# Experts' affine norm moved to the row copies, tile tables in pieces, no values in the second attention block

### What is the reference?

```python
# first block, x: (16, 128, 1024)
g = group_norm(x)
q, k, v = feat(wq @ g), feat(wk @ g), wv @ g          # feat = elu + 1, 8 heads
x = x + (k v^T) q / max(q . sum(k), 1e-6)

# second block, t: (16, 1024, 128) tokens
u = layer_norm(t)
q, k, v = split(u @ W_qkv + b_qkv)
q, k = q - mean(q), k - mean(k)
k2 = l2_normalize(k*k / (sum(k*k) + 1e-7), axis=tokens)
q2 = l2_normalize(q*q / (sum(q*q) + 1e-7), axis=channels)
t2 = q2 @ (k2^T @ v) / sqrt(1024)                     # per image
t = t + (v + t2) @ W_out + b_out

# third block, per token
xn = layer_norm(t); top two of softmax(t @ Wr + br)
y_e = gelu((xn * ln_g[e] + ln_b[e]) @ W1[e] + b1[e]) @ W2[e] + b2[e]
t = t + w1 * y_first + w2 * y_second
```

### Which lines change?

Second block: values are no longer made per token. TensorE makes keys alone (128 columns, one step for eight tiles), sums the products of normalised squared keys and normalised tokens with a column of ones beside them, transposes that sum, and multiplies it with the product of value and output weights; the value bias enters through the column of ones. The keys' norm has its own small copy on VectorE. ScalarE normalises the tokens of the router ahead of the squares of all keys. Experts: gain and shift of the norm are applied where ScalarE copies the transposed rows of a tile, and the scaling of the weights and the product of weights and shift, both early in the loop, are left out. The tile tables are built in smaller pieces between more turns and tiles.

```diff
 
-            def b_key_value(half):
-                def step(n, h, p):
-                    if half:
-                        pe.wait_ge(bkv_sb, 2 * n + 1)
-                    else:
-                        pe.wait_ge(q2_ready, n + 1)
-                    for j in range(HALF):
-                        t = half * HALF + j
-                        if j % 2 == 0:
-                            bias(PB[:, j * 2 * P:(j + 2) * 2 * P], kv_bias3)
-                        last = mm(PB[:, j * 2 * P:(j + 1) * 2 * P], UT[:, t * P:(t + 1) * P], wkc[:, P:3 * P],
-                                  start=False, stop=(j % 2 == 1))
-                    last.then_inc(bkv_psum, 1)
-                return step
+            def b_key(n, h, p):
+                pe.wait_ge(q2_ready, n + 1)
+                for j in range(2):
+                    bias(PB[:, j * 512:(j + 1) * 512], k_bias3)
...
             def b_kv_sums(n, h, p):
                 pe.wait_ge(k2n, n + 1)
-                pe.wait_ge(bkv_sb, 2 * n + 2)
+                pe.wait_ge(u_ready, n + 1)
                 if some(n):
                     pe.wait_ge(kvo_ready, n)
                 for t in range(TILES):
-                    last = mm(PSB[:, 0:P], KV[:, t, P:2 * P], K2N[:, t, :], start=(t == 0), stop=(t == TILES - 1))
-                last.then_inc(kvt_psum, 1)
+                    last = mm(PSB[:, 0:P + 1], K2N[:, t, :], U[:, t, 0:P + 1], start=(t == 0), stop=(t == TILES - 1))
+                last.then_inc(s2_psum, 1)
 
             def b_key_norm(n, h, p):
                 pe.wait_ge(k4_sums, n + 1)
-                if some(n):
-                    pe.wait_ge(kvt_sb, n)
-                mm(PSB[:, P:P + 1], k4s, ones[:, 0:1]).then_inc(kn_psum, 1)
+                pe.wait_ge(ut_ready, 2 * n + 2)
+                mm(PU[:, 0:1], k4s, ones[:, 0:1]).then_inc(kn_psum, 1)
+
+            def b_sums_turned(n, h, p):
+                pe.wait_ge(s2_sb, n + 1)
+                turn(PSB[:, 0:P], S2[:, 0:P]).then_inc(s2t_psum, 1)
 
             def b_kv_out(n, h, p):
-                pe.wait_ge(kvt_sb, n + 1)
-                mm(PSB[:, 0:P], KVT[:, 0:P], W["wout"]).then_inc(kvo_psum, 1)
+                pe.wait_ge(s2t_sb, n + 1)
+                mm(PSB[:, 0:P], S2T, wvo[:, :]).then_inc(kvo_psum, 1)
 
             def b_output(n, h, p):
...
                     a_group_mean(*im[0])
                 if im[0]:
                     a_group_var(*im[0])
-                if im[2]:
-                    b_key_value(1)(*im[2])
                 if im[3]:
                     c_transpose(0)(*im[3])
                 if im[2]:
...
                     c_transpose(1)(*im[3])
                 if im[2]:
                     b_key_norm(*im[2])
+                if im[2]:
+                    b_sums_turned(*im[2])
                 if im[0]:
                     a_key_value(0)(*im[0])
                 if im[2]:
...
                 if im[0]:
                     a_attend(0)(*im[0])
                 if im[1]:
-                    b_key_value(0)(*im[1])
-
-            def before(i):
-                if i == 3:
-                    pe.wait_ge(b1_ready, 1)
-                if i == 1:
-                    pe.wait_ge(ffn_in, 48)
-                    for e in range(EXPERTS):
-                        for c in range(CHUNKS):
-                            k = e * CHUNKS + c
-                            last = mm(PC[:, k:k + 1], w1_all[:, e, c * P:(c + 1) * P], W["ln_bT"][:, e:e + 1])
-                    last.then_inc(lnb_psum, 1)
...
+                    b_key(*im[1])
...
 
-            def b_key_value(half):
-                def step(n, h, p):
-                    act.wait_ge(bkv_psum, 2 * n + half + 1)
-                    if some(n):
-                        act.wait_ge(k2_inv, 2 * n)
-                    if some(n):
-                        act.wait_ge(kvt_psum, n)
-                    if some(n):
-                        act.wait_ge(k4, n)
-                    for j in range(HALF):
-                        t = half * HALF + j
-                        act_of(K2[:, t, :], PB[:, j * 2 * P:j * 2 * P + P], ACT.Square, accum_out=k2s[:, t:t + 1])
-                    act_of(KV[:, half * HALF:(half + 1) * HALF, P:2 * P], tiles(PB, HALF)[:, :, P:2 * P], ACT.Copy
-                           ).then_inc(bkv_sb, 1)
-                return step
+            def b_key(n, h, p):
+                act.wait_ge(bk_psum, n + 1)
+                if some(n):
+                    act.wait_ge(k2_inv, 2 * n)
+                if some(n):
+                    act.wait_ge(s2_psum, n)
+                if some(n):
+                    act.wait_ge(k4, n)
+                for t in range(TILES):
+                    last = act_of(K2[:, t, :], PB[:, t * P:(t + 1) * P], ACT.Square, accum_out=k2s[:, t:t + 1])
+                last.then_inc(bk_sb, 1)
...
-                act.wait_ge(kvt_psum, n + 1)
-                act.wait_ge(kn_psum, n + 1)
+            def b_kv_sums(n, h, p):
+                act.wait_ge(s2_psum, n + 1)
+                if some(n):
+                    act.wait_ge(s2t_psum, n)
+                if some(n):
+                    act.wait_ge(kvo_ready, n)
+                act_of(S2[:, 0:P + 1], PSB[:, 0:P + 1], ACT.Copy).then_inc(s2_sb, 1)
+
+            def b_sums_turned(n, h, p):
+                act.wait_ge(s2t_psum, n + 1)
                 if some(n):
                     act.wait_ge(kvo_psum, n)
-                if some(n):
-                    act.wait_ge(kn_rt, n)
-                act_of(KVT[:, 0:P + 1], PSB[:, 0:P + 1], ACT.Copy).then_inc(kvt_sb, 1)
+                act_of(S2T, PSB[:, 0:P], ACT.Copy).then_inc(s2t_sb, 1)
 
             def c_normalise(n, h, p):
...
             def turn_body(im):
                 if im[3]:
                     b_query_norm(*im[3])
-                if im[3]:
-                    b_key_value(0)(*im[3])
                 if im[4]:
                     c_normalise(*im[4])
                 if im[3]:
-                    b_key_value(1)(*im[3])
+                    b_key(*im[3])
                 if im[5]:
                     c_weight_exp(*im[5])
                 if im[4]:
                     b_key_fourth(*im[3])
                 if im[1]:
                     a_query(*im[1])
+                if im[3]:
+                    b_kv_sums(*im[3])
                 if im[4]:
                     c_transpose(1)(*im[4])
                 if im[3]:
-                    b_kv_out(*im[3])
+                    b_sums_turned(*im[3])
                 if im[3]:
                     b_query_turned(*im[3])
...
                 if im[2]:
                     b_query(*im[2])
 
-            def before(i):
-                if i == 2:
-                    act.wait_ge(lnb_psum, 1)
-                    for e in range(EXPERTS):
-                        last = act_of(w1_all[:, e, :], w1_all[:, e, :], ACT.Copy, scale=W["ln_gT"][:, e:e + 1])
-                    last.then_inc(w1_scaled, 1)
-
-            turns(act, turn_body, IMAGES + 3, before)
+            turns(act, turn_body, IMAGES + 3)
 
...
                     act.wait_ge(h_psum, CHUNKS * (t - 1))
-                act_of(XT[q % 2], PX, ACT.Copy).then_inc(xt_ready, 1)
+                act.wait_ge(affine_ready, t + 1)
+                affine = AFC[q % AFF_RING]
+                act_of(XT[q % 2], PX, ACT.Identity, bias=affine[:, CHUNKS + 1:AFF], scale=affine[:, CHUNKS:CHUNKS + 1]
...
+            def b_norm_stats(n, h, p):
+                dv.wait_ge(t_l0, 2 * n + 2)
+                apart(dv)
+                for t in range(TILES):
+                    last = v.bn_stats(bsB[:, t, :], t_tile(n, t))
+                last.then_inc(lnb_bs, 1)
+
             def b_norm(n, h, p):
-                dv.wait_ge(t_l0, 2 * n + 2)
-                norm_stats(n, bsB, mvB, lnb_bs, lnb_mv)
+                dv.wait_ge(lnb_bs, n + 1)
+                apart(dv)
+                for t in range(TILES):
+                    last = v.bn_aggr(mvB[:, t, :], bsB[:, t, :])
+                last.then_inc(lnb_mv, 1)
+                dv.wait_ge(lnb_mv, n + 1)
                 if some(n):
                     dv.wait_ge(lnb_r, n)
...
-                dv.wait_ge(kn_inv, 2 * n + 1)
+                dv.wait_ge(kn_inv, 3 * n + 1)
                 v.reciprocal(nri, nr).then_inc(kn_inv, 1)
-                dv.wait_ge(kn_inv, 2 * n + 2)
+                dv.wait_ge(kn_inv, 3 * n + 2)
+                dv.wait_ge(s2_sb, n + 1)
+                v.tensor_scalar(KB, bvo[:, :], S2[:, P:P + 1], nri, ALU.mult, ALU.mult).then_inc(kn_inv, 1)
+                dv.wait_ge(kn_inv, 3 * n + 3)
                 dv.wait_ge(kvo_psum, n + 1)
                 if some(n):
                     dv.wait_ge(p2_psum, n)
-                v.tensor_scalar(KVO, PSB[:, 0:P], nri, None, ALU.mult).then_inc(kvo_ready, 1)
+                v.scalar_tensor_tensor(KVO, PSB[:, 0:P], nri, KB, ALU.mult, ALU.add).then_inc(kvo_ready, 1)
 
             def b_output(n, h, p):
...
                 if im[2]:
                     b_key_norm(*im[2])
```

(148 more changed lines are left out.)

72 lines of the change are left out of this document (34 added, 38 removed).

### What does the profiler show before the change?

How to read it: one execution, slowest core, us unless ns; L and a number is a source line. 1 busy time by engine, 2 the same in 40 slices (tenths; PEclk the granted TensorE clock), 3 DMA queues, 4 the chain that set the end, 5 groups by cost and what they waited for, 6 DMA issues and landing times.

```text
span 1170.0 us, 26843 instructions
## 1 busy us (share of the span) xinstructions
PE 1042.0 (89%) x6730; PEld 906.9 (78%) x6731; DVE 650.4 (56%) x2561; ACT 723.3 (62%) x2142; POOL 662.8 (57%) x612
## 2 busy tenths in 40 slices
PE   4778998889999888998769899999999999999990
PEld 2746777777777776777648889999999999999990
DVE  5336787878878787877745622222222222227765
ACT  1256777677677777767545455555555555558883
POOL 0012267776876677786646556666665555555551
PEclk8579999999999999999958899999999999999995
DMA  7001012211222121111021222322222222256755
GB/s 296 5 32 37 37 65 65 69 50 48 73 73 64 61 71 55 47 49 36 31 61 42 64 72 82 119 80 79 79 82 73 72 71 71 69 175 234 276 199 226
DMA packets 50441, 102.05 MB, mean 87 GB/s; under 512 B 12461, under 2 KB 30903, under 8 KB 50129
## 3 DMA queue, kind: packets, MB, share of 16 engines
q1 hardware_dynamic: 31104, 58.93, 16.0%
q0 software_dynamic: 16832, 34.12, 8.4%
q10 hardware_dynamic: 2448, 8.39, 1.8%
HBM read 57.70 MB, written 44.60 MB: 87 GB/s over the span
## 4 chain that ended last, share of the span: by engine, by line
PE 69%; DVE 13%; issue 6%; ACT 4%; POOL 2%; DVEq 1%; DMA 0%; POOLq 0%; ACTq 0%; SPq 0%
PE psum L444 65%; ACT arena L756 4%; PE psum L447 4%; DVE arena L1166 2%; POOL slots_dram L1589 1%; DVE arena L1195 1%; DVE arena L1126 1%; POOL arena L1550 1%; DVE arena L1523 1%; DVE arena L1171 1%; DVE t_all L1230 1%; DVE mi L1280 1%; DVE arena L1514 0%; DVE arena L1139 0%; DVE arena L1275 0%
## 5 line engine op out<-in xcount | busy, mean ns | idle before, releaser
L756 ACT ACTIVATE arena<-psum 128x128 f32<-128x128 f32 (+4 forms) x647 | 272.8, 455 | 348.2 <-PE psum L447 230.8
L444 PE MATMUL psum<-arena 128*128 128x256 f32 (+3 forms) x2104 | 417.6, 337 | 19.4 <-DVE arena L1140 8.5
L1632 POOL DMA_INDIRECT y_dram<-arena x270 | 272.2, 1008 | 198.6 <-issue 112.7
L444 PEld LDWEIGHTS psum<-arena 128*128 128x128 f32 x2104 | 338.5, 197 | 54.7 <-issue 12.4
L1589 POOL DMA_INDIRECT slots_dram<-xn,pos x256 | 259.3, 1013 | 78.6 <-issue 78.6
L444 PEld LDWEIGHTS psum<-w_all,arena 128*128 128x128 f32 x2160 | 263.4, 193 | 7.4 <-issue 0.4
L444 PE MATMUL psum<-w_all,arena 128*128 x2160 | 264.0, 276 | 0.0
L756 ACT ACTIVATE arena<-psum,arena 128x256 f32<-128x256 f32 x540 | 235.3, 474 | 12.3 <-PE psum L444 8.1
L1475 DVE TENSOR_TENSOR arena<-psum,b_all 128x256 f32<-128x256 f32 x135 | 57.3, 425 | 254.3 <-PE psum L444 252.9
L1550 POOL TENSOR_TENSOR arena<-arena,m_half 128x1 f32<-128x1 f32 (+2 forms) x48 | 94.6, 1971 | 139.2 <-DVE arena L1114 104.4
L444 PE MATMUL psum<-wkc,arena 128*128 128x256 f32 (+1 forms) x512 | 115.0, 360 | 0.0
(11 more groups left out here) (167 smaller groups left out, 1000.8 us busy)
## 6 DMA issues: line engine op xcount, KB each, us to landing
arena<-slots_dram SPq DMA_DIRECT2D x135, 132.0 KB, 2.1
arena<-y_dram SPq DMA_DIRECT2D x30, 512.0 KB, 4.5
arena<-in_x SPq DMA_DIRECT2D x16, 512.0 KB, 4.0
t_all<-in_xt SPq DMA_DIRECT2D x16, 512.0 KB
out_dram<-arena ACTq DMA_DIRECT2D x15, 512.0 KB, 3.8
y_dram<-arena POOLq DMA_INDIRECT x270, 2.3
w_all<-in_w SPq DMA_DIRECT2D x2, 2048.0 KB, 13.2
slots_dram<-xn,pos POOLq DMA_INDIRECT x256
```

Source lines behind the costliest of these rows:

```text
L444: return nc.tensor.matmul(o, lhsT, rhs, start=start, stop=stop)
L756: return nc.scalar.activation(o, i, f, **kw)
L1632: g.indirect_dma_start(y_dram, bass.IndirectOffsetOnAxis(ap=XS[q][:, j, P:P + 1].bitcast(U32), axis=0), YS[q][:, j, :], None, bounds_check ...
```

### What were the times without the change?

| | |
|---|---|
| runs, median (lowest to highest) | 1172.12 us (1169.77 to 1176.71) |
| profiled execution, time / span | 1171.79 us / 1170.0 us |
| TensorE busy | 1042.0 us (89%) |
| TensorE weight load busy | 906.9 us (78%) |
| ScalarE busy | 723.3 us (62%) |
| GpSimd busy | 662.8 us (57%) |
| VectorE busy | 650.4 us (56%) |
| chain that ended last, largest shares | PE 69%, DVE 13%, issue 6%, ACT 4% |
| mean granted TensorE clock | 0.942 of full |

### Faster or slower?

Change in run time: +0.47%.

The changed kernel takes 1178.35 us (median of 15 runs, 1174.82 to 1181.2), the kernel before 1172.91 us in the same comparison. The ratio is 1.0047 with a 95% interval of 1.003 to 1.0063: half a per cent slower, where 1145 us was forecast.

What follows compares the result with a forecast made beforehand. A loop turn was taken as TensorE's work plus a ring of short waits through VectorE and ScalarE, the experts' stage as later bound by TensorE. Savings 12 + 6 + 6 + 3 = 27 us gave 1145 us, 8 in 10 within 1126 to 1162.

Steps and rivals of the forecast that it cites:

- the sum over the loop's turns: Image loop: 1.7 us less on TensorE and other changes per turn, counted as 0.8 us saved, 12 us over 15 turns.
- The step on the experts' stage: Experts' stage: late tables built in pieces save 3 us; from there TensorE bounds the time, the new row copy off its path.
- At the end of the loop 6 us were forecast: Loop's end: one key block replaces two key-value blocks, 4 to 5 us; 2.4 us of table work leave the chain.
- its three terms: Savings outside the loop's turns: 6 us ahead of the loop, 6 us at its end, 3 us in the experts' stage.
- Ahead of the loop 6 us were forecast: Before the image loop: ScalarE's first-layer weight scaling, 4.14 us on the chain, and 32 one-column products go, about 6 us.
- The late tables in pieces: Experts' stage, 660 to 760 us: TensorE idles 4.3 us while VectorE builds late tables; pieces remove most, 3 us.
- The feared case: Image loop: late tokens' shift puts key squares and keys' chain back 2 us in each of 15 turns, about 1180 us; slower 0.03.

### Why was the prediction wrong?

The forecast was 1145 us, 27 us faster than before; the kernel became 5.4 us slower, outside the range of 1126 to 1162 us and on the other side.

**What made it slower.** The main cause is the place and length of VectorE's code. Eleven instructions more in the image loop and 17 more ahead of it moved the loop's end 28 instructions on, and from then on VectorE had to fetch the loop's start again when it jumped back: the queue that carries its instructions moved 30 packets of 8 KB in 410 us of the loop instead of 11. VectorE paused about 3 us at each of the four jumps back, 12.7 us in all, and the ten turns took 14.3 us longer than with the same loop and no pause (359.7 against 345.3 us). With 17 once-run instructions taken out ahead of the loop and nothing changed in it, the kernel took 1160.88 us instead of 1178.35; with 28 put ahead of the loop of the kernel before, that took 1196.92 us instead of 1173.2, with the same pauses. The second cause is a third register load per tile on VectorE: one load fewer gave 1169.55 us. With both put right the kernel took 1152.74 us, 1.7% less than before.

**The step that failed** was the sum over the loop's turns, "0.8 us saved per turn, 12 us". It priced VectorE's additions as two operations of 0.5 us together and took code as free. Without the pauses a turn lasts 34.2 us, as before the change: nothing was gained per turn either. A turn has three parts, measured between three steps of VectorE: from masking the first block's sums to scaling the keys, from there to scaling the product of keys and weights, and from there to the next masking. 1.7 us of TensorE's work and the value copies went from the first part, in which VectorE works almost without a gap: 11.3 us before, 11.2 after. The second part became 1 us longer (8.3 to 9.3 us). Two rows of one turn, of the changed kernel without the 17 instructions ahead of the loop, show by what:

```profile
325.40 0.16 DVE L1213 COPY arena<-psum 128x1 f32<-128x1 f32 x1 [0.61 <-PE psum L449]
...
327.80 0.35 DVE L1222 TENSOR_SCALAR arena<-bvo,arena 128x128 f32<-128x128 f32 x1
```

VectorE waits for the small product of the keys' norm and copies it, and it multiplies the value bias; neither stood there before. The last part became 1.1 us shorter, 14.8 to 13.7 us, and that goes with TensorE's clock. Stretches of the kernel before and of the changed one, as us, busy us of PE, PEld, DVE, ACT and POOL, then the granted clock:

```profile
338.00:342.00 4.00, 4.00 (x23) 3.38 (x22) 3.46 (x34) 3.94 (x9) 3.09 (x4) 0.66 0.15 51
```

```profile
324.00:329.00 5.00, 4.87 (x18) 3.27 (x19) 3.81 (x5) 1.85 (x4) 4.09 (x4) 0.66 0.66 172
```

In the kernel before the low clock falls into the output products, which are in the last part, in six of nine turns; in the other three it does not, and there the last part takes 13.7, 14.1 and 13.7 us. In the changed kernel it falls around the border of the first part and the second, and these last as long, 11.2 and 9.3 us, with TensorE at full clock. Seven products of constants per turn, put into TensorE's idle time in the kernel with both losses put right, moved the low clock back into the last part and cost 17.6 us (1170.31 against 1152.74 us).

**The step on the experts' stage failed too.** "From there on TensorE bounds the time" holds up to tile 105, where the changed kernel is 1.1 us ahead as it was 1.0 us at tile 15. Behind it each tile carries half of a final sum on VectorE, and there the third load made VectorE slower than TensorE's 3.73 us per tile: 113.9 us for 29 tiles instead of 106.

**What held.** At the end of the loop 6 us were forecast, for one key block in place of two key-value blocks and for table work that leaves the chain, and 6.5 us were gained; another 2.4 us from turn 16 to tile 0 are table work that only moved ahead of the measuring point. Outside the loop and up to the final sums the change gave 15.7 us (7.5 ahead of the loop, 6.5 and 1.7), where 15 us were forecast. That the sum came so near is luck, as the reasons given for two of its three terms were wrong.

Ahead of the loop 6 us were forecast, 4.14 of them for the scaling of the first-layer weights on ScalarE, and 7.5 us were gained. The row of 4.14 us was read wrongly: the changed kernel, in which that scaling is gone, has the same row at 55.82 us, and it is mostly the tokens' norm. The scaling took 5.01 us from 50.70 us on. What went from TensorE is the product of weights and shift, which the forecast left at some 2 us:

```profile
L444 PE MATMUL psum<-wts,w_all 128*128 128x1 f32 x64 | 13.7, 350 | 0.0
```

These are all such products in the first 110 us of the kernel before. The products of the first block that come behind them start at 50.52 us, and without them at 39.57 us.

The late tables in pieces were to take most of TensorE's idle time between 660 and 760 us away, 3 us. They did not: TensorE is busy for 95.69 of 100 us there in both kernels, and its waits only became shorter and more: from 630 to 760 us two of up to 3.0 us before, five of up to 1.6 us after, 4.3 and 4.2 us in all. The 1.7 us gained from tile 0 to tile 15 go with the granted clock, 0.89 from 660 to 690 us before and 1.00 after; this was not tried by itself.

**The feared case**, key squares put back by the tokens' norm, did not come: ScalarE's wait is there (7.3 us in 150 us), but with the order turned round the kernel took 1178.4 us, the same time.

**What stays open.** The four pauses are 12.7 us and the same loop without them is 14.3 us shorter, though it still has 0.5 us of idle time at each jump. The rest goes with the clock: behind a pause TensorE runs at its lower clock for some us (granted clock 0.59 from 345 to 349 us). Over the 12 us behind each pause the granted clock was 0.72, 0.86, 0.86 and 0.72, and the last parts of these four turns took 18.6, 16.4, 16.6 and 18.3 us. In the same loop without pauses the clock was 1.00 in two such stretches and these parts took 13.7 to 13.9 us. This is read from the traces and was not tried by itself. Nor was it tried which of the operations added between keys and product costs how much of the 1 us, or what less work on VectorE would give.

### What carries over to other kernels?

Count an engine's instructions in a loop and ahead of it when you change them, and look at the instruction queue between two jumps: if it was silent and now carries packets, the loop may no longer stay on chip, and moving a few once-run instructions away can bring it back, as it did here. Read what a turn lasts from the steps that hand over to each other, not from the busiest engine's idle time: work taken from TensorE in a part that VectorE sets gives nothing. Where an engine's busy share looks low, add its register loads before hanging another one on it.

### What did the runs show of the hardware?

The same loop of 368 VectorE instructions runs with 11 packets of instructions over 410 us or with 30, depending only on 17 instructions ahead of it, and the difference is 14.3 us in ten turns and 17.5 us in the kernel's time. The old loop of 357 goes from 11 to 28 packets when 28 instructions are put ahead, and its ten turns take 14.8 us longer.

A register load on VectorE looks like nothing in the busy times, but one per tile was worth 7.8 us over the 29 tiles in which VectorE was the slowest engine, 0.27 us each, and 8.8 us of the kernel's time.

More work for TensorE in its idle time can cost more than the work: the clock fell to the lower level anyway, later in the turn and in a worse place, for 17.6 us in all.
